# 16-wide attention: the turn of a group's output and the normalisation placed earlier in their bodies

**Profile.** One profiled execution on the slowest core, in us unless ns is written; L12 is line 12 of the kernel. 1 busy time (PEld: TensorE's weight loads), 2 busy tenths in 40 slices (PEclk: granted clock), 3 DMA queues, 4 the chain that ended last, 5 costly groups with the idle time before them and its releaser, 6 DMA issues. The chain is left out here.

```text
span 3013.9 us, 42178 instructions
## 1 busy us (share of the span) xinstructions
PE 2597.5 (86%) x13500; PEld 1400.1 (46%) x13598; DVE 1914.5 (64%) x4613; ACT 1738.1 (58%) x2858; POOL 1073.3 (36%) x1343
## 2 busy tenths in 40 slices
PE   7899977949999995777899799999768888888887
PEld 4233347923333332334233459888524545444452
DVE  6777761157788884227788511111689999999953
ACT  3566621137777772111577423332469999999953
POOL 4100011044444441212000040001568888888840
PEclk9899988979999997888799999999969999999999
DMA  5211146834444446991122359997420000100011
GB/s 164 69 51 50 52 166 198 274 83 112 103 101 102 102 106 237 422 385 59 56 65 67 113 185 307 335 343 235 138 63 22 22 18 22 29 22 22 15 31 46
DMA packets 270332, 376.18 MB, mean 125 GB/s; under 512 B 125472, under 2 KB 214432, under 8 KB 246944
## 3 DMA queue, kind: packets, MB, share of 16 engines
q1 hardware_dynamic: 250544, 339.57, 35.6%
q0 software_dynamic: 8704, 20.99, 2.5%
q10 hardware_dynamic: 10864, 12.91, 1.2%
HBM read 273.71 MB, written 49.15 MB: 107 GB/s over the span
## 5 line engine op out<-in xcount | busy, mean ns | idle before, releaser
L3258 DVE TENSOR_TENSOR_SCAN L3x_behind<-L3x_first_exp,L3x_beside_scan 128x513 f32<-128x513 f32 x256 | 309.7, 1210 | 0.0
L3138 POOL TENSOR_TENSOR L3x_fade<-L3x_behind,L3x_apart 128x1024 f32<-128x1024 f32 x128 | 280.8, 2193 | 71.8 <-DVE L3x_behind L3258 48.8
L1401 ACT ACTIVATE L1x_probs<-L1x_scores,L1x_neg_max 128x512 f32<-128x512 f32 x256 | 173.4, 682 | 118.4 <-DVE L1x_neg_max L1461 117.5
L3176 ACT ACTIVATE L3x_first_exp<-L3x_scores,L3x_nm 128x512 f32<-128x512 f32 x256 | 223.5, 873 | 9.9 <-DVE L3x_nm L3250 9.7
L3204 ACT ACTIVATE L3x_probs_T<-L3x_probs_tp 128x512 f32<-128x512 f32 x256 | 199.0, 778 | 13.3 <-PE L3x_probs_tp L3066 13.1
L813 DVE CUSTOM_DVE_ANT_0 L0x_masked_scores<-L0x_s,L0x_mask_q 128x512 f32<-128x512 f32 x256 | 167.0, 685 | 61.7 <-issue 54.5
L1731 ACT ACTIVATE L2f_hiddenT<-L2f_hidden_ps,L2f_b1s 128x128 f32<-128x128 f32 x312 | 97.4, 363 | 188.4 <-PE L2f_hidden_ps L1681 188.4
L1461 DVE TENSOR_REDUCE L1x_neg_max<-L1x_scores 128x2 f32<-128x1024 f32 x128 | 156.0, 1220 | 64.3 <-PE L1x_scores L1305 64.3
L3184 ACT ACTIVATE L3x_fade<-L3x_fade,L3x_rl 128x512 f32<-128x512 f32 x256 | 196.4, 923 | 0.0
L808 DVE TENSOR_REDUCE L2x_neg_max<-L2x_s 128x1 f32<-128x512 f32 x256 | 164.6, 685 | 44.9 <-PE L2x_s L704 44.6
L3250 DVE TENSOR_REDUCE L3x_nm<-L3x_scores 128x1 f32<-128x512 f32 x256 | 173.2, 677 | 19.3 <-remote 16.0
(11 more groups left out here) (541 smaller groups left out, 6088.0 us busy)
## 6 DMA issues: line engine op xcount, KB each, us to landing
L1x_probs_T<-L1x_probs_blocks SPq DMA_DIRECT2D x635, 64.0 KB, 2.0
L2f_w1s<-in_L_w SPq DMA_DIRECT2D x39, 1024.0 KB, 5.6
L2f_w2s<-in_L_w SPq DMA_DIRECT2D x39, 1024.0 KB, 7.1
L1f_w1s<-in_L_w SPq DMA_DIRECT2D x32, 1024.0 KB, 18.5
L1f_w2s<-in_L_w SPq DMA_DIRECT2D x32, 1024.0 KB, 12.3
L0f_w1s<-in_L_w SPq DMA_DIRECT2D x16, 1024.0 KB, 5.8
L0f_w2s<-in_L_w SPq DMA_DIRECT2D x16, 1024.0 KB, 7.2
L1x_probs_T<-L1x_probs_blocks POOLq DMA_DIRECT2D x128, 64.0 KB, 2.1
```

The costliest lines, as they stand in the source:

```text
L1401: nc.scalar.activation(p[:, n % 3, h, :], s[:, n % 2, h, :], ACT.Exp, bias=nmax[:, n % 4, h:h + 1], accum_out=den[:, n % 4, h:h + 1]).then ...
L3138: nc.gpsimd.tensor_tensor(fz[:, f:f + 2, :], bs[:, fb:fb + 2, 0:S], w, ALU.mult).then_inc(y_done, 1)
L3176: nc.scalar.activation(ex[:, t, 1:S + 1], sA[:, t % 2, :], ACT.Exp, bias=nm1[:, f:f + 1]).then_inc(e_done, 1)
L3258: nc.vector.tensor_tensor_scan(bs[:, f, :], ex[:, t, :], beside[:, 0:1].to_broadcast([P, S + 1]), 0.0, ALU.add, ALU.bypass).then_inc(f_don ...
```

**Starting point.**

| | us |
|---|---|
| time, median of 3 runs (lowest to highest) | 3008.94 (3002.07 to 3009.72) |
| the profiled execution's own time | 3015.8 |
| its span in the profile | 3013.9 |
| PE busy | 2597.5 (86%) |
| VectorE (DVE) busy | 1914.5 (64%) |
| ScalarE (ACT) busy | 1738.1 (58%) |
| GpSimd (POOL) busy | 1073.3 (36%) |

**Reference program.**

```python
    def _L0_xattn_ref(q, k, v, mask, wq, bq, wk, bk, wv, bv, wo, bo):
        ...
        query = _split_heads(q @ wq.T + bq)
        key_h = _split_heads(k @ wk.T + bk)
        value = _split_heads(v @ wv.T + bv)
        scale = 1.0 / math.sqrt(DK)
        scores = jnp.einsum('bhqd,bhkd->bhqk', query, key_h) * scale
        scores = jnp.where(mask == 0, jnp.float32(-1000000000.0), scores)
        attn = jax.nn.softmax(scores, axis=-1)
        x = jnp.einsum('bhqk,bhkd->bhqd', attn, value)
        x = x.transpose(0, 2, 1, 3).reshape(q.shape[0], -1, H * DK)
        return x @ wo.T + bo
```

**Change tried.** In the first unit of a group TensorE's `turn_o` moves from behind to ahead of the first two score blocks, and VectorE's `normalise` moves from behind the second maximum of the body to behind the first. The two changes act in both attentions; nothing else differs.

```diff
                     shifted(u, i, 0)
+                    if r == 0 and not (isinstance(u, int) and u < 8):
+                        turn_o(g + (-2), (q + 1) % 2)
                     if last > 2:
                         scores(u + 2, (i + 2) % 8, [0, 1])
-                    if r == 0 and not (isinstance(u, int) and u < 8):
-                        turn_o(g + (-2), (q + 1) % 2)
                     if last > 1:
                         turn_max(u + 1, (i + 1) % 8)
...
                     if last > 2:
-                        maxima(u + 2, (i + 2) % 8, [0, 1])
+                        maxima(u + 2, (i + 2) % 8, [0])
                     if i % 4 == 0 and not (isinstance(u, int) and u < 8):
                         normalise(g + (-2), i // 4)
                     if last > 2:
-                        maxima(u + 2, (i + 2) % 8, [2, 3])
+                        maxima(u + 2, (i + 2) % 8, [1, 2, 3])
                         max_parts(u + 2, (i + 2) % 8)
```

**Estimate beforehand.** TensorE and VectorE releasing each other closely were taken as the bound in both attentions. Weighing delays of 14 x 1.2 = 17 us unmasked and 14 x 0.9 = 12.6 masked gave 3008.9 + 29 = 3038 us, 8 in 10 between 3026 and 3046.

**After the run.** The kernel now needs 0.87% more time.

| | before | after |
|---|---|---|
| time, median (lowest to highest), 5 runs each | 3008.94 us (3002.07 to 3010.2) | 3030.54 us (3026.07 to 3043.2) |
| ratio to before, 95% interval | | 1.0087 (1.0061 to 1.0113) |
| profiled execution, own time | 3015.8 us | 3030.29 us |
| its span | 3013.9 us | 3028.4 us |

What follows compares the result with a forecast made beforehand.

Steps and rivals of the forecast that it cites:

- The direction and the mechanism: Both attentions: TensorE and VectorE release each other closely, no work is removed, two steps change places; 29 us slower, chance 0.90.
- The turn waits for ScalarE's copy in the unmasked attention: TensorE, unmasked attention: the turn can't start earlier than the copy allows, so TensorE idles 0.4 us before it.
- The turn holds the masked attention's scores by 0.54 us: TensorE, masked attention: the copy is ready there, and the turn makes the maxima 0.54 us later.
- The weighing follows the second maximum instead of the product: TensorE, both attentions: weighing starts about 0.4 us after the second maximum; with the turn, 1.2 us later unmasked, 0.9 masked.
- Nothing gives the delay back: Unmasked attention: the weighing holds the next body, with no slack to recover the delay, so 14 x 1.2 = 17 us.
- The strongest other way: TensorE: weighing follows the earlier product, waits of 0.88 us masked and 0.15 unmasked vanish, 14 us, 2995 us; faster 0.05.

**Why the prediction was right, and which terms were too large.**

The main cause of the slowdown is the place of the turn on TensorE. The turn is the four transposes that turn a group's output back; it now stands ahead of the two score blocks that VectorE waits for, and so makes the maxima of one unit in each of 14 groups later, by 0.45 us in the masked attention and 0.82 us in the other. With that half of the change alone the two attentions became 6.3 and 11.5 us longer, 17.8 us in all, where the whole change costs 24.2 us there, and the kernel 1.0053 times as long (1.0035 to 1.0072). Moving the normalisation alone, on VectorE, cost 0.27 and 0.28 us per group, about 7.6 us in all, with a ratio of 1.0023 (1.0005 to 1.0041).

- *The direction and the mechanism.* The prediction said slower, because two engines that release each other closely get their steps in a later order while no work is removed. Measured: 3030.54 us in place of 3008.94, ratio 1.0087 (1.0061 to 1.0113); 3038 was forecast. The busy time of TensorE and VectorE changed by 6 and 1 us in 3000, so it is order and not work.
- *The turn waits for ScalarE's copy in the unmasked attention.* Right. Before the change two score blocks filled that time. Now the turn starts 0.77 us after the body's first matmul, where a score block started 0.44 us after it: 0.33 us are the wait. The scores start 0.49 us behind the turn, 0.82 us later in all. That was forecast as 0.97: the old start of the turn, 0.87 us after the body's first matmul, was taken as the earliest possible, and the turn as holding the scores for 0.56 us.
- *The turn holds the masked attention's scores by 0.54 us.* Too large: they start 0.43 us after the turn. Before the change the instructions behind the turn, the small transposes of the maxima, started 0.53 to 0.54 us after it; the score blocks that stand behind it now start sooner. The four transposes are shown as 0.60 us busy, so what a moved group costs is the distance between starts, and that depends on what comes behind it.
- *The weighing follows the second maximum instead of the product.* The weighing is the matmuls by the values, the product the last step of the normalisation. Right: TensorE's list has the fourth score block ahead of the weighing, and that block waits for the second maximum, which now comes behind the normalisation. When the weighing was put ahead of this block, it started 0.15 us after the product ended in the unmasked attention, and the kernel's ratio to before fell from 1.0087 to 1.0038 (1.0024 to 1.0053). In the unmasked attention the size was right too: 2.29 us from the first maximum to the weighing, forecast and measured. In the masked one the body grew by 0.67 us where 0.9 was forecast. Of the 0.23 us too much 0.10 is the turn's and the rest a slip in the sum: maxima 0.54 us later, the second maximum (0.6) no longer ahead of the product, and 0.6 and 0.4 us behind it in place of 0.14 give 0.80, not 0.9. Measured, the product starts 0.62 us sooner after the first maximum, and the weighing 0.86 us later after the product's start: 0.24 us, where those terms give 0.26.
- *Nothing gives the delay back.* Right. The ordinary unit that follows takes 3.53 us in the unmasked attention before and 3.52 after, and 4.13 us both times in the masked one, and the stretches grew by 14 times the delay of one group, 14 x 0.67 and 14 x 1.06 us. The sum was forecast as 29 us and was 24.2; the medians differ by 21.6.
- *The strongest other way* was that the weighing would gain from the earlier product, 14 us in all, since TensorE had waited for it 0.88 us in each group of the masked attention. That wait did vanish, but a wait of 1.45 us for the second maximum came in its place on the score block ahead. The new wait looks like the price of moving the normalisation and isn't: with only the normalisation moved, the two attentions together lost about 7.6 us, not 20, since most of the new wait takes the place of the old one. The gain exists only where the weighing is free to start: put ahead of the fourth score block, it made the masked attention 8.5 us shorter than with the change alone, within 0.9 us of the kernel before.

What is argued and not isolated: that the extra 0.33 us in the unmasked attention are the wait for ScalarE's copy is read from the trace (the copy ends at 1574.31, the turn starts at 1574.36); no kernel with a shorter copy was run.

**What to carry to other kernels.**

When two engines alternate through semaphores, the instructions that the other engine waits for go first, and work that waits for a third engine goes behind them: it fills idle time there and makes idle time ahead of them. To price a reordering, write down for each engine the list of one body with its releases, and follow the chain to the first instruction of the next body; a vanished wait counts only if the instruction ahead of the waiter doesn't now wait longer. Use distances between starts, not durations, for groups of pipelined matmuls, and where unchanged code scatters by several microseconds, compare stretches of the trace around the changed code, or the distance from one group to the next where the granted clock is the same.

**What was not expected of the hardware.**

Four fp32 transposes of 128 x 128 in a row are shown as 0.60 to 0.66 us busy, but score blocks behind them start 0.43 us after them where the engine had been running, and 0.49 us in the unmasked attention, where the turn had just waited for its operand. The small bf16 transposes, which stood behind them before the change, start 0.53 to 0.54 us after them. Unchanged code of about 1065 us between the two attentions took between 1063.1 and 1070.8 us in five traces; the mean granted clock from 380 to 1420 us was 0.91 in the two longest and 0.92 to 0.93 in the others, which goes with it and doesn't prove that the clock is the cause.
